# First loads on two queues, an identity built on GpSimd, and up-products two tiles at a time

## The chip, the cores and the metric

The kernel runs on the 8 NeuronCores of one Trainium2 chip, each on 2 of the 16 items of x, with no exchange between them. The metric is device microseconds of the slowest core. The hardware profiler takes one execution; times in the text count from that execution's first instruction on the core.

## The reference

```python
xn = _layernorm(x)                                  # x: (16, 256, 128), over the last axis
x = x + attn(xn) + ffn(xn)

def attn(x):                                        # 16 heads of 8
    q, k, v = x @ W_q.T, x @ W_k.T, x @ W_v.T
    a = einsum('bihd,bjhd->bhij', q, k) * decay / sqrt(8)
    y = groupnorm(einsum('bhij,bjhd->bihd', a, v)) * gn_weight + gn_bias
    return y @ W_o.T

def ffn(z):
    for _ in range(2):
        x = z * rsqrt(mean(z * z) + 1e-6) * norm_w
        combine = top-2 of 4 groups, top-1 of 2 experts in each, from x @ w_macro.T and x @ w_micro
        h = silu(einsum('td,efd->tef', x, w1))      # 8 experts, f = 256
        z = z + einsum('ted,te->td', einsum('tef,edf->ted', h, w2), combine)
    return z
```

## The kernel before

**Tiles.** A core's 512 tokens are four tiles of 128 (`TI`), in two halves of 256 (`halves()`, one item each). Features lie on the partitions for the products, so zn (the normalised tokens) is transposed on TensorE (`norm_transpose`, L404) against a 128x128 identity, `ident`. The identity is the first 128 columns of `hd`, a table of 163 columns that also holds the router's weights and norm_w and comes by one DMA.

**Products in three parts.** Weights and activations are split in a high and a low fp32r part. ScalarE makes the high ones (`weights_high` L645: w1hi; `norm_high` L652: zhi), VectorE the low ones (`weights_low` L789: w1lo; `norm_low` L794: zlo). Each product of the first layer is w1hi x zhi + w1lo x zhi + w1hi x zlo. The sixteen 128-row tiles of w1 are k = 0 to 15. `expert_up(r, k)` (L437, L438, L439) does one tile for all 512 tokens. For k = 0 and 1 `half_up(r, k, half)` (L453, L456, L459) does 256 tokens at a time. ScalarE then applies Silu (`hidden`, L680) and `down` products follow.

**Order of the work.** Each engine has its own program, written out by hand and held together by semaphores. Tables name the step (round, k) at which a side job is put in: `PE_AT`, `ACT_AT`, `DVE_AT`, `POOL_AT`. Two rounds of the feed-forward part run over sixteen steps; the attention's products are strewn between them.

- SyncE's queue (SP) issues, in this order: x's first half, its second half (L368), tiles 2 and 3 of w1 (L370), then the rest of the weights. ScalarE's queue issues `hd` (L736) and tiles 0 and 1 of w1 (L737).
- VectorE: four memsets (`spare`, `zeros`, `z_more`, `vpad`: L1012 to L1015); `layernorm()` with statistics for the first half (two L770), then for the second; zn of the first half, zn of the second (L783); w1lo of tiles 0 and 1; zlo of both halves; the low part of the router's weights (L1024); z (`z_more`, L783 again, four tiles); w1lo of tiles 2 and 3, and of the next four.
- GpSimd: a small memset and k0's memset (L1101, L1102); then powers for the normalisation (L1106), each after VectorE's variances.
- TensorE: `WARM` = 24 products of zeros (L611); a wait for `hd`; the transposes of both halves; `FILL` = 4 products of zeros (L616); the four `half_up`; x's transposes (L410); the router's products, `logits`, of both halves (L421, L423); then `expert_up` from k = 2 on with the side jobs.
- ScalarE: the router's high part (L740), after `hd`; w1hi of tiles 0 and 1; zhi of both halves; w1hi of the next tiles; then `hidden`, and after `hidden` of k = 1 a copy of the transposed x (`ret_x`, L685).

`expert_up(0, 2)` waits for w1hi and w1lo of tiles 2 and 3 before its first product:

```python
if r == 0 and k == TB:
    pe.wait_ge(s_w1hi[0], 2)
    pe.wait_ge(s_w1lo[0], 2)
```

Of the kernel before, what the change touches and what calls it, by code (L numbers as in the profile page):

```python
# [51 lines left out]
RMS_EPS = 1e-6  # L52
TOPK_EPS = 1e-9

WARM = 24
FILL = 4
LAST = E - 1
WHOLE = E - 2
# [6 lines left out]


PE_AT = {
    "logits": ((0, 0), (0, 0), (1, 0), (1, 0)),
    "project": ((0, 2), (0, 3)),
    "keys_values": ((0, 4), (0, 5)),  # L70
    "state": ((0, 6), (0, 7)),
# [35 lines left out]

HEAD = {}
TAIL = {}
for _table, _items in ((HEAD, (("ident", P), ("earlier", NG * NG), ("wins_needed", NG),  # L110
                               ("router", NR), ("norm_w", 1), ("gn_w", 1), ("gn_b", 1))),
                       (TAIL, (("kdecay_tok", STATES * Q), ("qdecay", STATES * Q), ("headmask", P), ("headmean", P),
                               ("own", 2 * QP)))):
    _at = 0
    for _name, _w in _items:
        _table[_name] = (_at, _at + _w)
        _at += _w
# [13 lines left out]
def head_constants():  # L131
    import numpy as np

    return {
        "ident": np.eye(P),
        "earlier": np.tile((np.arange(NG)[:, None] > np.arange(NG)[None, :]).reshape(1, -1), (P, 1)),
        "wins_needed": np.tile(np.arange(NG)[None] - 1.0, (P, 1)),
    }
# [59 lines left out]
def program(nc, x, head, w_proj, w1, w2, tail, decay, out):  # L198
    with ExitStack() as ctx:
# [6 lines left out]
        def sem(name):  # L206
            return ctx.enter_context(nc.semaphore(name))
# [4 lines left out]
        def head_of(name):  # L212
            return hd[:, HEAD[name][0]:HEAD[name][1]]
# [1 line left out]
        def tail_of(name):  # L215
            return tl[:, TAIL[name][0]:TAIL[name][1]]

        ident = head_of("ident")
        half = sb("minus_half", [P, TI])
        decay_sb = sb("decay_sb", [P, QUARTERS, QP * Q])  # L220
        wproj = sb("wproj", [P, 4, D])
# [64 lines left out]

        s_x = [sem(f"s_x_{n}") for n in range(BC)]
        s_half = sem("s_half")
        s_head = sem("s_head")
        s_wproj = sem("s_wproj")  # L290
        s_w1 = [sem(f"s_w1_{g}") for g in range(NW)]
# [69 lines left out]
        @block.sync  # L361
        def _(sp):
            def load_weights(dst, src, g, done):
                sp.dma_start(dst[:, g * WG:(g + 1) * WG, :], src[g].rearrange("p (k n) -> p k n", k=WG))\
                    .then_inc(done[g], 16)

            for n, _, tiles in halves():
                sp.dma_start(xin[:, tiles[0]:tiles[-1] + 1, :].rearrange("p t d -> p (t d)"),  # L368
                             x.rearrange("(b p t) d -> b p (t d)", b=BC, t=TB)[n]).then_inc(s_x[n], 16)
            sp.dma_start(w1nat[:, TB:WG, :], w1[0].rearrange("p (k n) -> p k n", k=WG)[:, TB:WG, :])\  # L370
                .then_inc(s_w1[0], 16)
            load_weights(w1nat, w1, 1, s_w1)
            sp.dma_start(wproj[:], w_proj.rearrange("p (m n) -> p m n", m=4)).then_inc(s_wproj, 16)
            load_weights(w1nat, w1, 2, s_w1)
            load_weights(w1nat, w1, 3, s_w1)
            sp.dma_start(tl[:], tail).then_inc(s_tail, 16)
            for g in range(NW):
                load_weights(w2nat, w2, g, s_w2)
            sp.dma_start(decay_sb[:], decay.rearrange("p (g n) -> p g n", g=QUARTERS)).then_inc(s_decay, 16)

            sp.wait_ge(s_acc, acc_of(1, LAST, TB - 1))
            sp.dma_start(out.rearrange("(b p t) d -> b p (t d)", b=BC, t=TB)[0],
                         total[:, 0:TB, :].rearrange("p t d -> p (t d)")).then_inc(s_out, 16)
            sp.wait_ge(s_acc, acc_of(1, LAST, TB))
            sp.dma_start(out.rearrange("(b p t) d -> b t p d", b=BC, t=TB)[1, 0], total[:, TB, :]).then_inc(s_out, 16)
            sp.wait_ge(s_out, 16 * (BC + 1))

        @block.tensor
        def _(pe):
# [48 lines left out]
                pe.matmul(o, w1lo[:, k, :], zhi[:], start=False, stop=False)  # L438
                pe.matmul(o, w1hi[:, k, :], zlo[:], start=False, stop=True).then_inc(s_up, 1)  # L439

            def half_up(r, k, half):

                cols = slice(half * T, (half + 1) * T)
                if half == 0:
                    if r == 0 and k == 0:
                        pe.wait_ge(s_w1hi[0], 1)
                    wait(pe, s_h, r * K + k - 1)
                    if r > 0:
                        pe.wait_ge(s_acc, acc_of(r - 1, LAST, k))
                if k == 0:  # L450
                    pe.wait_ge(s_zhi, BC * r + half + 1)
                o = up[k][:, cols]
                pe.matmul(o, w1hi[:, k, :], zhi[:, cols], start=True, stop=False, skip_group_check=True)  # L453
                if r == 0 and k == 0 and half == 0:
                    pe.wait_ge(s_w1lo[0], 1)
                pe.matmul(o, w1lo[:, k, :], zhi[:, cols], start=False, stop=False, skip_group_check=True)  # L456
                if k == 0:
                    pe.wait_ge(s_zlo, BC * r + half + 1)
                mm = pe.matmul(o, w1hi[:, k, :], zlo[:, cols], start=False, stop=True, skip_group_check=True)  # L459
                if half == 1:  # L460
                    mm.then_inc(s_up, 1)

            def down_tile(o, e, t):
                toks = slice(t * P, (t + 1) * P)
# [144 lines left out]
            pe.wait_ge(s_zeros, 1)  # L609
            for _ in range(WARM):  # L610
                pe.matmul(up[0][:, 0:T], zeros[:, 0:P], zeros[:], start=True, stop=True)  # L611
            pe.wait_ge(s_head, 16)
            norm_transpose(0, 0)
            norm_transpose(0, 1)
            for _ in range(FILL):
                pe.matmul(up[0][:, 0:T], zeros[:, 0:P], zeros[:], start=True, stop=True)  # L616
            for r in range(ROUNDS):
                half_up(r, 0, 0)
                half_up(r, 1, 0)
                half_up(r, 0, 1)  # L620
                half_up(r, 1, 1)
                if r == 0:
                    x_transpose()
                others(r, 0)
                for s in range(2, K):
# [12 lines left out]
        def _(act):  # L638
# [79 lines left out]
            def others(r, s):  # L718
# [14 lines left out]

            act.wait_ge(s_spare, 1)
            act.activation(spare[:, 1:2], spare[:, 0:1], ACT.Silu)
            act.dma_start(hd[:], head).then_inc(s_head, 16)  # L736
            act.dma_start(w1nat[:, 0:TB, :], w1[0].rearrange("p (k n) -> p k n", k=WG)[:, 0:TB, :])\  # L737
                .then_inc(s_w1_first, 16)
            act.wait_ge(s_head, 16)
            act.activation(router_w[:, 0:NR], head_of("router"), ACT.Copy).then_inc(s_router_hi, 1)  # L740
            weights_high(0, slice(0, TB))
            for n, cols, _ in halves():
                norm_high(0, n, cols)
            weights_high(0, slice(TB, WG))
            weights_high(1)
            for r in range(ROUNDS):
# [17 lines left out]
        def _(dve):  # L764
# [253 lines left out]
            layernorm_apply(zn, 0, 2, range(TB, TI), s_zn)  # L1018

            weights_low(0, slice(0, TB))  # L1020
            for n, cols, _ in halves():
                norm_low(0, n, cols)
            dve.wait_ge(s_router_hi, 1)
            dve.tensor_tensor(router_w[:, NR:], head_of("router"), router_w[:, 0:NR].bitcast(F32), ALU.subtract)\  # L1024
                .then_inc(s_router_lo, 1)
            layernorm_apply(z, 1, 3, range(TI), s_z)
            weights_low(0, slice(TB, WG))
            weights_low(1)
# [18 lines left out]
        def _(pool):  # L1047
# [51 lines left out]
                    group_affine()  # L1099

            pool.memset(half[:], -0.5).then_inc(s_half, 1)  # L1101
            pool.memset(k0[:].rearrange("p b c n s -> p (b c n s)"), 0.0).then_inc(s_zero_k, 1)  # L1102
            pool.wait_ge(s_half, 1)
            for n, (row, tiles) in enumerate(((0, slice(0, TB)), (0, slice(TB, TI)), (1, slice(0, TI)))):
# [58 lines left out]
```

## Time and profile before

| | |
|---|---|
| median of 2 runs | 81.08 us (80.72 to 81.45) |
| profiled execution | 80.78 us |
| its span, slowest core (7) | 78.9 us; other cores 78.0 to 78.7 |
| PE busy | 74.4 us, 94% of the span, 746 products |
| VectorE, ScalarE, GpSimd busy | 50.8, 32.4, 9.0 us |
| DMA `hd`, 81.5 KB | 3.0 us from issue to landing |
| DMA w1 tiles 0 and 1, 128 KB, ScalarE's queue | 5.2 us |
| DMA x, two halves of 128 KB, SyncE's queue | 3.3 us (median of the two) |

The span goes from a core's first instruction to its last; 1.88 us of the execution lie around it. Busy times are sums over stages that have different limits, so what the first stage waits for is read from the timeline, not from them.

### The profile page before, as it was taken

The numbers are of one execution on the slowest core, as the hardware profiler recorded it, in microseconds if no ns is written. First come the engines' busy times: TensorE is split into PE (matmuls) and PEld (weight loads), VectorE is DVE, ScalarE is ACT, GpSimd is POOL, SyncE is SP. The second block draws the span as 40 slices with busy tenths as digits, with TensorE's granted clock in tenths as the row PEclk, the third lists the DMA queues.
The fourth block names the chain that finished last, engine by engine and source line by source line (L and its number), as shares of the span: only waits on it lengthen the run. The fifth ranks groups of instructions, "written<-read, shape, count | busy, mean of one in ns | idle before, by whom it ended". The sixth has DMA issues, their size and how long they took to land.

```text
span 78.9 us, 2259 instructions; the slowest of 8 cores (78.0 to 78.9 us)
## 1 busy us (share of the span) xinstructions
PE 74.4 (94%) x746; PEld 66.3 (84%) x746; DVE 50.8 (64%) x185; ACT 32.4 (41%) x69; POOL 9.0 (11%) x26
## 2 busy tenths in 40 slices
PE   1998999999999999999999999999999999999970
PEld 1996976667999798979999988989989898998960
DVE  2867895779899699379656745187691715325570
ACT  3413783878722333233322362562638336054100
POOL 4036200000000000000000330741600000000000
PEclk9999999999999999999999999999999999999999
DMA  0949999200000000000000000000000000000012
GB/s 0 165 140 309 323 279 350 110 8 0 4 0 0 0 8 0 0 12 0 0 0 0 0 8 0 0 8 0 0 4 0 0 0 0 8 0 0 0 66 67
DMA packets 2602, 3.69 MB, mean 47 GB/s; under 512 B 288, under 2 KB 1312, under 8 KB 2592
## 3 DMA queue, kind: packets, MB, share of 16 engines
q1 hardware_dynamic: 2160, 3.28, 13.8%
q10 hardware_dynamic: 432, 0.28, 2.2%
q8 instruction: 6, 0.10, 0.5%
q14 instruction: 4, 0.03, 0.1%
HBM read 3.30 MB, written 0.26 MB: 45 GB/s over the span
## 4 chain that ended last, share of the span: by engine, by line
PE 86%; DMA 5%; DVE 3%; issue 1%; POOL 1%; SPq 0%; DVEq 0%; POOLq 0%
PE down L465 15%; PE down L467 15%; PE up L437 10%; PE up L439 8%; PE up L438 8%; DMA xin<-x 5%; PE yy L571 3%; PE score L509 2%; PE score L551 2%; PE yy L562 2%; PE up L465 2%; PE up L453 1%; DVE total L825 1%; PE up L459 1%; PE mix L421 1%; PE down L404 1%
## 5 line engine op out<-in xcount | busy, mean ns | idle before, releaser
L680 ACT ACTIVATE hf<-up 128x512 f32<-128x512 f32 x32 | 18.9, 599 | 29.2 <-PE up L439 26.3
L465 PE MATMUL down<-w2nat,hf 128*128 128x128 f32 x112 | 21.7, 275 | 0.0
L467 PE MATMUL down<-w2nat,hf 128*128 128x128 f32 x112 | 21.7, 275 | 0.0
L465 PEld LDWEIGHTS down<-w2nat,hf 128*128 128x128 f32 x112 | 17.9, 191 | 1.0
L467 PEld LDWEIGHTS down<-w2nat,hf 128*128 128x128 f32 x112 | 17.0, 192 | 0.0
L825 DVE SCALAR_TENSOR_TENSOR total<-down,combine_tok,total 128x128 f32<-128x128 f32 x28 | 8.0, 344 | 9.1 <-PE down L467 8.8
L437 PE MATMUL up<-zhi,w1hi 128*128 128x512 f32 x28 | 13.5, 483 | 0.0
L439 PE MATMUL up<-zlo,w1hi 128*128 128x512 f32 x28 | 11.0, 394 | 0.0
L438 PE MATMUL up<-zhi,w1lo 128*128 128x512 f32 x28 | 11.0, 393 | 0.0
L825 DVE SCALAR_TENSOR_TENSOR z_more<-down,combine_tok,z_more 128x128 f32<-128x128 f32 x28 | 8.2, 345 | 3.4 <-PE down L467 3.3
L611 PE MATMUL up<-zeros 128*128 128x256 f32 x24 | 5.5, 421 | 1.6 <-DVE zeros L1013 1.6
L611 PEld LDWEIGHTS up<-zeros 128*128 128x128 f32 x24 | 5.2, 328 | 1.6 <-issue 1.6
L437 PEld LDWEIGHTS up<-zhi,w1hi 128*128 128x128 f32 x28 | 5.3, 190 | 1.3 <-issue 0.8
L439 PEld LDWEIGHTS up<-zlo,w1hi 128*128 128x128 f32 x28 | 5.3, 188 | 1.2
L438 PEld LDWEIGHTS up<-zhi,w1lo 128*128 128x128 f32 x28 | 5.3, 190 | 0.8 <-issue 0.5
L1052 POOL TENSOR_TENSOR rstd<-ms,minus_half 128x2 f32<-128x2 f32 x2 | 1.4, 696 | 36.9 <-DVE squares_dve L802 35.6
L645 ACT ACTIVATE w1hi<-w1nat 128x512 fp32r<-128x512 f32 (+1 forms) x5 | 2.6, 541 | 2.4 <-DMA w1nat<-w 2.4
L973 DVE TENSOR_TENSOR A<-score,decay_sb 128x512 f32<-128x512 f32 x4 | 2.6, 686 | 1.2 <-PE yy L551 1.2
L789 DVE TENSOR_TENSOR w1lo<-w1nat,w1hi 128x512 fp32r<-128x512 f32 (+1 forms) x5 | 2.8, 582 | 0.3 <-ACT w1hi L645 0.3
L1106 POOL TENSOR_TENSOR scales<-ab,minus_half 128x2 f32<-128x2 f32 (+1 forms) x3 | 2.4, 807 | 4.1 <-DVE ab L775 3.2
L551 PEld LDWEIGHTS score<-qmask,kT 32*64 32x64 f32 x64 | 1.9, 130 | 0.7 <-issue 0.7
L551 PE MATMUL yy<-qmask,kT 32*64 32x128 f32 x32 | 2.4, 279 | 0.0
(155 smaller groups left out, 114.9 us busy)
## 6 DMA issues: line engine op xcount, KB each, us to landing
w2nat<-w SPq DMA_DIRECT2D x4, 256.0 KB, 7.5
w1nat<-w SPq DMA_DIRECT2D x3, 256.0 KB, 6.0
tl<-tail SPq DMA_DIRECT2D x1, 322.0 KB, 7.3
xin<-x SPq DMA_DIRECT2D x2, 128.0 KB, 3.3
wproj<-w_proj SPq DMA_DIRECT2D x1, 256.0 KB, 6.0
decay_sb<-decay SPq DMA_DIRECT2D x1, 256.0 KB, 7.3
w1nat<-w ACTq DMA_DIRECT2D x1, 128.0 KB, 5.2
w1nat<-w SPq DMA_DIRECT2D x1, 128.0 KB, 5.4
```

The lines of the kernel that those rows point to most:

```text
L437: pe.matmul(o, w1hi[:, k, :], zhi[:], start=True, stop=False)
L438: pe.matmul(o, w1lo[:, k, :], zhi[:], start=False, stop=False)
L439: pe.matmul(o, w1hi[:, k, :], zlo[:], start=False, stop=True).then_inc(s_up, 1)
L465: pe.matmul(o[:, toks], hf[:, FC * e, toks], w2nat[:, FC * e, :], start=True, stop=False, skip_group_check=True)
L467: return pe.matmul(o[:, toks], hf[:, FC * e + 1, toks], w2nat[:, FC * e + 1, :], start=False, stop=True, skip_group_check=True)
L551: mm = pe.matmul(o, kT[rows, toks], qmask[rows, side::2, toks], start=True, stop=True, tile_position=(QROWS * quarter, Q * side), skip_gro ...
L611: pe.matmul(up[0][:, 0:T], zeros[:, 0:P], zeros[:], start=True, stop=True)
L645: act.activation(w1hi[:, cols, :].rearrange("p k n -> p (k n)"), w1nat[:, cols, :].rearrange("p k n -> p (k n)"), ACT.Copy).then_inc(s_w1h ...
L680: act.activation(hf[:, k, :], up[n % 2][:, :], ACT.Silu).then_inc(s_h, 1)
L789: dve.tensor_tensor(w1lo[:, cols, :], w1nat[:, cols, :], w1hi[:, cols, :].bitcast(F32), ALU.subtract)\
L825: dve.scalar_tensor_tensor(out=dst, in0=src, scalar=combine[:, e // PG, e % PG, t:t + 1], in1=dst, op0=ALU.mult, op1=ALU.add).then_inc(s_a ...
L973: dve.tensor_tensor(A[:, item, first:first + BURST, quarter, :], score_bank[quarter][:, 0:BURST * P].rearrange("p (c n) -> p c n", c=BURST ...
```

## The change

- SP's queue: x's first half, then tiles 0 and 1 of w1 (which ScalarE's queue issued before). ScalarE's queue: x's second half, then `hd`.
- `hd` is without its identity (35 columns). GpSimd makes `ident`: a memset of ones and an `affine_select`, between its two memsets. TensorE's first transposes wait for `s_ident` in place of `s_head`.
- `WARM` is 20. The second half's transposes go behind the first half's w1hi products.
- `half_up(r, half)` now does both tiles: w1hi x zhi for k = 0 and 1, then w1lo x zhi for both, then w1hi x zlo for both, in both rounds.
- In the first round `logits` of each half follow that half's products, ahead of x's transposes.
- ScalarE: w1hi of tiles 0 and 1, then the wait for `hd`, zhi of the first half, the router's high part, zhi of the second half. VectorE: the router's low part goes between zlo of the first and of the second half.

```diff
-WARM = 24
+WARM = 20
-    "logits": ((0, 0), (0, 0), (1, 0), (1, 0)),
+    "logits": (None, None, (1, 0), (1, 0)),
-        ident = head_of("ident")
+        ones = sb("ones", [P, P])
+        ident = sb("ident", [P, P])[:]
...
-            for n, _, tiles in halves():
-                sp.dma_start(xin[:, tiles[0]:tiles[-1] + 1, :]..., x...[n]).then_inc(s_x[n], 16)
+            sp.dma_start(xin[:, 0:TB, :]..., x...[0]).then_inc(s_x[0], 16)
+            sp.dma_start(w1nat[:, 0:TB, :], w1[0]...[:, 0:TB, :]).then_inc(s_w1_first, 16)
...
+            def half_up(r, half):
+                cols = slice(half * T, (half + 1) * T)
+                outs = [up[k][:, cols] for k in range(TB)]
+                for k, o in enumerate(outs):
+                    if half == 0:
+                        if r == 0 and k == 0:
+                            pe.wait_ge(s_w1hi[0], 1)
+                        wait(pe, s_h, r * K + k - 1)
+                        if r > 0:
+                            pe.wait_ge(s_acc, acc_of(r - 1, LAST, k))
+                    if k == 0:
+                        pe.wait_ge(s_zhi, BC * r + half + 1)
+                    pe.matmul(o, w1hi[:, k, :], zhi[:, cols], start=True, stop=False, skip_group_check=True)
+                if r == 0 and half == 0:
+                    norm_transpose(0, 1)
+                    pe.wait_ge(s_w1lo[0], 1)
+                for k, o in enumerate(outs):
+                    pe.matmul(o, w1lo[:, k, :], zhi[:, cols], start=False, stop=False, skip_group_check=True)
+                pe.wait_ge(s_zlo, BC * r + half + 1)
+                for k, o in enumerate(outs):
+                    mm = pe.matmul(o, w1hi[:, k, :], zlo[:, cols], start=False, stop=True, skip_group_check=True)
+                    if half == 1:
+                        mm.then_inc(s_up, 1)
...
-            pe.wait_ge(s_head, 16)
+            pe.wait_ge(s_ident, 1)
             norm_transpose(0, 0)
-            norm_transpose(0, 1)
...
             for r in range(ROUNDS):
-                half_up(r, 0, 0)
-                half_up(r, 1, 0)
-                half_up(r, 0, 1)
-                half_up(r, 1, 1)
+                half_up(r, 0)
                 if r == 0:
+                    logits(0, 0)
+                half_up(r, 1)
+                if r == 0:
+                    logits(0, 1)
                     x_transpose()
...
+            act.dma_start(xin[:, TB:TI, :]..., x...[1]).then_inc(s_x[1], 16)
             act.dma_start(hd[:], head).then_inc(s_head, 16)
-            act.dma_start(w1nat[:, 0:TB, :], w1[0]...[:, 0:TB, :]).then_inc(s_w1_first, 16)
+            weights_high(0, slice(0, TB))
             act.wait_ge(s_head, 16)
+            norm_high(0, 0, slice(0, T))
             act.activation(router_w[:, 0:NR], head_of("router"), ACT.Copy).then_inc(s_router_hi, 1)
-            weights_high(0, slice(0, TB))
-            for n, cols, _ in halves():
-                norm_high(0, n, cols)
+            norm_high(0, 1, slice(T, ITEM))
...
             pool.memset(half[:], -0.5).then_inc(s_half, 1)
+            pool.memset(ones[:], 1.0).then_inc(s_ones, 1)
+            pool.wait_ge(s_ones, 1)
+            pool.affine_select(ident, ones[:], [[1, P]], ALU.is_equal, 0.0, base=0, channel_multiplier=-1)\
+                .then_inc(s_ident, 1)
```

## Rows read from the trace of the kernel before

**Rows 1.** Spans of two cores, with the granted TensorE clock

```profile
core 1: 78.0 us, clock 1.000
...
core 7: 78.9 us, clock 1.000
```

**Rows 2.** Chain that ended last, core 7: start us, us, what

```profile
1.50 3.83 DMA xin<-x
...
8.97 0.12 PE up L453
...
12.27 0.33 PE up L437
```

**Rows 3.** PE's waits, whole span, core 7: us in total, times, longest

```profile
PE down L404 <- DVE zn L783: 0.3, 1, 0.3
```

**Rows 4.** Timeline, core 7: start us, us, engine, line, out<-in, count [idle before <-releaser]

```profile
1.10 0.74 POOL L1102 MEMSET k<- 128x768 f32 x1
...
1.23 0.27 DVE L1013 MEMSET zeros<- 128x256 f32 x1
...
1.65 5.46 PE L611 MATMUL up<-zeros 128*128 128x256 f32 x24 [1.65 <-DVE zeros L1013]
...
1.89 1.76 DVE L1015 MEMSET vpad<- 128x2048 f32 x1 [0.37 <-issue]
...
3.89 0.49 DVE L770 BATCH_NORM_STATS2 stats<-xin 128x6 f32<-128x128 f32 x2 [0.23 <-DMA xin<-x]
...
5.42 0.49 DVE L770 BATCH_NORM_STATS2 stats<-xin 128x6 f32<-128x128 f32 x2 [0.48 <-DMA xin<-x]
...
6.44 0.60 DVE L783 TENSOR_SCALAR zn<-xin,mv,scales 128x128 f32<-128x128 f32 x2
...
7.07 0.42 ACT L645 ACTIVATE w1hi<-w1nat 128x256 fp32r<-128x256 f32 x1 [2.40 <-DMA w1nat<-w]
7.44 0.60 DVE L783 TENSOR_SCALAR zn<-xin,mv,scales 128x128 f32<-128x128 f32 x2 [0.40 <-POOL scales L1106]
...
7.94 0.56 PE L404 MATMUL down<-hd,zn 128*128 128x128 f32 x2 [0.34 <-DVE zn L783]
7.96 0.42 DVE L789 TENSOR_TENSOR w1lo<-w1nat,w1hi 128x256 fp32r<-128x256 f32 x1
...
8.59 0.48 ACT L652 ACTIVATE zhi<-down,hd 128x256 fp32r<-128x256 f32 x1 [0.42 <-PE down L404]
...
9.17 0.48 DVE L794 SCALAR_TENSOR_TENSOR zlo<-down,hd,zhi 128x256 fp32r<-128x256 f32 x1 [0.39 <-ACT zhi L652]
...
9.57 0.16 DVE L1024 TENSOR_TENSOR router_w<-hd,router_w 128x12 fp32r<-128x12 f32 x1
...
9.65 1.11 DVE L783 TENSOR_SCALAR z_more<-xin,mv,scales 128x128 f32<-128x128 f32 x4
...
10.67 1.03 DVE L789 TENSOR_TENSOR w1lo<-w1nat,w1hi 128x256 fp32r<-128x256 f32 x2
...
11.24 0.25 PE L421 MATMUL mix<-router_w,zhi 128*128 128x24 f32 x1
...
12.13 0.48 PE L437 MATMUL up<-zhi,w1hi 128*128 128x512 f32 x1
...
50.98 1.18 POOL L1056 TENSOR_TENSOR total<-z_more,xin 128x512 f32<-128x512 f32 x1
```

**Rows 5.** The same on core 1

```profile
3.56 0.42 DVE L770 BATCH_NORM_STATS2 stats<-xin 128x6 f32<-128x128 f32 x2
...
4.47 0.48 DVE L770 BATCH_NORM_STATS2 stats<-xin 128x6 f32<-128x128 f32 x2
...
11.19 0.48 PE L437 MATMUL up<-zhi,w1hi 128*128 128x512 f32 x1
```

**Rows 6.** Stretch, core 7: us, busy PE, PEld, DVE, ACT, POOL (instructions), clock, DMA share, GB/s

```profile
4.00:4.50 0.50, 0.50 (x4) 0.50 (x4) 0.49 (x4) 0.04 (x1) 0.00 (x0) 1.00 0.00 0
```

**Rows 7.** Line L857, core 7: ns min/median/max of one, first and last start us

```profile
L857 DVE TENSOR_TENSOR beats<-logit x2: 215/456/696, 12.8 to 51.5; 128x64 f32<-128x64 f32 x2
```

More of the change, by code:

```diff
@@ L109 @@
 TAIL = {}
-for _table, _items in ((HEAD, (("ident", P), ("earlier", NG * NG), ("wins_needed", NG),
+for _table, _items in ((HEAD, (("earlier", NG * NG), ("wins_needed", NG),
                                ("router", NR), ("norm_w", 1), ("gn_w", 1), ("gn_b", 1))),
@@ L288, in program @@
         s_half = sem("s_half")
+        s_ones = sem("s_ones")
+        s_ident = sem("s_ident")
         s_head = sem("s_head")
@@ L365, in load_weights @@
                     .then_inc(done[g], 16)
-            for n, _, tiles in halves():
-                sp.dma_start(xin[:, tiles[0]:tiles[-1] + 1, :].rearrange("p t d -> p (t d)"),
-                             x.rearrange("(b p t) d -> b p (t d)", b=BC, t=TB)[n]).then_inc(s_x[n], 16)
+            sp.dma_start(xin[:, 0:TB, :].rearrange("p t d -> p (t d)"),
+                         x.rearrange("(b p t) d -> b p (t d)", b=BC, t=TB)[0]).then_inc(s_x[0], 16)
+            sp.dma_start(w1nat[:, 0:TB, :], w1[0].rearrange("p (k n) -> p k n", k=WG)[:, 0:TB, :])\
+                .then_inc(s_w1_first, 16)
             sp.dma_start(w1nat[:, TB:WG, :], w1[0].rearrange("p (k n) -> p k n", k=WG)[:, TB:WG, :])\
@@ L439, in expert_up @@
                 pe.matmul(o, w1hi[:, k, :], zlo[:], start=False, stop=True).then_inc(s_up, 1)
-            def half_up(r, k, half):
+            def half_up(r, half):
                 cols = slice(half * T, (half + 1) * T)
[L444 to L454, printed above, removed]
-                    pe.wait_ge(s_w1lo[0], 1)
[L456 to L461, printed above, removed]
@@ L735, in _ @@
             act.activation(spare[:, 1:2], spare[:, 0:1], ACT.Silu)
+            act.dma_start(xin[:, TB:TI, :].rearrange("p t d -> p (t d)"),
+                          x.rearrange("(b p t) d -> b p (t d)", b=BC, t=TB)[1]).then_inc(s_x[1], 16)
             act.dma_start(hd[:], head).then_inc(s_head, 16)
[L737 to L738 removed]
+            weights_high(0, slice(0, TB))
             act.wait_ge(s_head, 16)
+            norm_high(0, 0, slice(0, T))
             act.activation(router_w[:, 0:NR], head_of("router"), ACT.Copy).then_inc(s_router_hi, 1)
[L741 to L743 removed]
+            norm_high(0, 1, slice(T, ITEM))
             weights_high(0, slice(TB, WG))
@@ L1020, in _ @@
             weights_low(0, slice(0, TB))
-            for n, cols, _ in halves():
-                norm_low(0, n, cols)
+            norm_low(0, 0, slice(0, T))
             dve.wait_ge(s_router_hi, 1)
@@ L1025, in _ @@
                 .then_inc(s_router_lo, 1)
+            norm_low(0, 1, slice(T, ITEM))
             layernorm_apply(z, 1, 3, range(TI), s_z)
```

1 line of the change is left out of this document (removed).

## The prediction

> **What bounds the kernel now.** I read the spans of the cores first, then the chain that ended last, PE's waits, and the first 13 us of the timeline. The time is that of the slowest core: core 7 spans 78.9 us, core 1 78.0 [rows 1]. The chain of core 7 begins with the DMA of x's second half, 3.83 us from issue to landing, and reaches the first L437 at 12.27 [rows 2]. Over the whole span PE waits for another engine, the warm-up's start aside, for 0.3 us, before the second transposes [rows 3]. So behind the first L437 the kernel is PE's own stream. Core 7 starts it at 12.13 and ends 66.77 us later; core 1 starts it at 11.19 and ends 66.81 later [rows 1, 4, 5]. **The span is therefore the start of the first L437 plus 66.8 us**, and the change is worth what it moves that start on the slowest core.
>
> What sets that start is the DVE. On core 1 x's second half is there in time: the two pairs of L770 start at 3.56 and 4.47, 0.91 apart [rows 5]. On core 7 the first starts at 3.89, but the second only at 5.42, 0.62 later than 3.89 + 0.91; zn(0) and zn(1) start 1.02 and 2.02 after that, at 6.44 and 7.44 [rows 4]. The DMAs show why: from 4.0 to 4.5 us core 7 moved 0 GB/s [rows 6], and x's second half was caught in that hole.
>
> **The change part by part**, on core 7, with S the start of the first L770; I keep S = 3.89.
>
> *x's second half on ScalarE's queue.* It takes hd's place at the head of that queue and has only x's first half beside it. If it lands before the hole, the second L770 pair is bound by the DVE as on core 1: 4.80 instead of 5.42. Then zn(0) runs from 5.82 to 6.42 and zn(1) from 6.82 to 7.42, 0.62 earlier than now.
>
> *w1's first part second on SP's queue.* Today ACT's w1hi waits for it until 7.07 [rows 4]. In its new place it can land as late as x's second half did there, 1.50 + 3.83 = 5.33 [rows 2], so w1hi is done by some 5.9, before zhi(0) needs ACT at 6.97. The other end is today's 7.07, which would hold zhi(0) until 7.49 and cost 0.5. I take the first, since the place in the queue is the same. The rest of SP's list stands behind two DMAs of the same size as before: nothing.
>
> *hd.* It loses 128 of its 163 columns and goes behind x's second half. ACT waits for it only ahead of zhi(0), with both zhi, the router's copy and all hidden tiles queued behind; even at 5.4 it has 1.5 us to spare.
>
> *Identity on POOL.* New are a memset of 128 columns and an affine_select of 128, with a wait between, ahead of the 768-column memset. The select has no row. Below: the memset's rate, 0.74 us for 768 columns, gives some 0.2 with its start. Above: POOL's long two-input row, 1.18 us for 512 columns [rows 4]. I take 0.25, as it has one input. Either end is over by about 3.4, before the first L770 has given POOL its next work, and PE needs the identity near 6.2: hidden. One thing is not covered. DVE's vpad memset starts at 1.89, after 0.37 us of idle time and 0.05 after POOL's long memset ends [rows 4]; and L857, one instruction that ran in 215 and in 696 ns, was long the time it ran beside POOL's L1056 [rows 4, 7]. If POOL really holds vpad, it starts near 2.35 (at 0.2) to 3.35 (at 1.18), and S, 1.67 us behind it as on core 1 (1.89 to 3.56), is 4.0 to 5.0. With my 0.25 that costs 0.15. I count 0, because the DVE's memset of zeros ran beside the same POOL memset unhindered [rows 4]. The Trainium skill (SBUF — State Buffer, § SBUF: two separate sides) calls the port pair that DVE and GpSimd share an exclusive lock, held for a whole instruction. L857 agrees (696 ns against 215); by that rule the sum would come out 0.15 later, 79.85 us.
>
> *PE's order.* Twenty warm-ups instead of 24 (24 in 5.46 us, 0.22 each [rows 4]) free PE near 6.2 instead of 7.1. From the end of zn(1) at 8.04 to zhi(1) at 8.59 passed 0.55 us, and zhi takes 0.48 [rows 4]. So zhi(0) runs from 6.97 to 7.45. The four fills, still at the slow pace, end near 7.65. Then PE does the two w1hi products (0.12 each [rows 2]) to 7.9, the second transposes to 8.2, and the two w1lo products, whose weights the DVE finishes at 7.8 (0.42 behind zn(1)), to 8.45. zlo(0), 0.48 behind those on the DVE, is ready at 8.3; its two products end at 8.7, logits(0,0) at 9.15 (eight logit products lie between 11.24 and 12.13 now, 0.11 each [rows 4]). zhi(1) starts 0.65 after its transposes (7.94 to 8.59 now) and runs from 8.55 to 9.03. Four products of the second half end at 9.6.
>
> *DVE behind it.* Today's spacing [rows 4] is zlo(1) 0.10 after zhi(1) (9.07 to 9.17), the next DVE instruction 0.40 after that (9.57), w1lo 1.02 after z_more's start (9.65 to 10.67). So zlo(1) starts at 9.13, z_more at 9.53, w1lo of tiles 2 and 3 at 10.55; 0.42 later, at 10.97, it is done. The router's low part (0.16) moves into the DVE's idle time before zlo(1): nothing, and PE asks for it at 8.7 when it is ready at 8.4. PE meanwhile does the last two products to 9.9, logits(0,1) to 10.4, and x's transposes as z_more delivers them, to 10.9. Then expert_up(2) waits for w1lo: **L437 starts at 11.04 instead of 12.13**. The eight logit products (0.89) that now lie between x's transposes and L437 go ahead of the transposes, and with them the cover of ACT's copy xT. What is left is expert_up(2) itself: three products of 512 columns, at twice 0.12 each some 0.7 us, against a copy of some 0.6 (zhi takes 0.48 for half the columns). I count 0, and 0.2 at the most.
>
> *Round two.* The same products in another order, nothing waited for; the first hidden tile starts two products (0.24) later under the logits' 0.89. Nothing.
>
> *Sum.* 12.13 - 11.04 = 1.09 us. The profiled run took 80.78 us, 1.88 more than its span, so 80.78 - 1.09 = **79.7 us**. That run lies 0.30 below the median, 81.08, of runs from 80.72 to 81.45. On core 1 (S = 3.56) the same steps give L437 at 10.71, a gain of 0.48, so the cores draw together. If all start as core 1, the time is 0.33 less, 79.4. Likeliest case, with its uncounted tenths: 79.3 to 80.0.
>
> **Rivals.**
>
> *x's second half is late again* (the change doesn't do what it says). For: the hole lay at 4 us, and w1's first part, which starts earlier now, shares the engines. Against: hd, 81.5 KB (163 columns of 128 rows), no longer lies ahead of or beside it. If one core has it land at 5.33 as today, the zn pairs and all that follows shift back by 0.62: 80.3 us. The Trainium skill (DMA: Bandwidth & Descriptors, § Issuing engines are not separate DMA queues) says that DMAs of all issuing engines interleave on the same 16 engines and that a second issuer saves issue time alone. By that rule the new queue as such brings nothing, and x gains by what is ahead of it only; no row here tells the two apart.
>
> *PE's slow pace lasts longer (the other side).* The warm-ups run 256 columns in 0.22 us, the lower level (1.2 GHz), though the granted clock reads 1.00 there [rows 6]; the half products at 0.12 run at the upper one (2.4 GHz) [rows 2]. Today PE goes from warm-ups through transposes into fills with 0.3 us of waiting [rows 3]. Afterwards it idles some 0.1 before and 0.15 within the first transposes, and again behind the second. If on one core that leaves it at the lower level from 7.65 until L437, the twelve half products cost 1.1 more and transposes and logits some 0.5: L437 at about 12.6, 81.2 us, slower than before. It decides once that loss passes 1.09, that is when the slow pace lasts beyond some 10.5 us. Against: twenty warm-ups still fill 4.4 us, and fills follow.
>
> *POOL holds vpad and the select is long.* At 1.18 us S is 5.0 and the time 80.8: no gain; beyond it, slower.
>
> **How the numbers follow.** Forecast case 0.50. x late 0.22 (80.0 to 80.4). Slow pace 0.13 (81.0 to 81.4). POOL long 0.09 (80.4 to 81.0). Better than 79.3, with S below 3.56 and w1lo off the path, 0.06. The range 79.0 to 81.0 leaves out the slow pace and a little of the last. A measurement of this kernel tells about 2% from no change, here 1.6 us, so faster means below 79.46. That takes a third of the forecast case and the last 0.06, some 0.24. Slower by 2% (82.7) needs two mishaps at once: 0.04. Within: 0.72.
>
> **What would show it.** Right: on every core the second L770 pair 0.9 after the first, the first L437 near 11.0 and 10.7, span less L437 still 66.8, spans drawn together below 78. Wrong: a second L770 pair near 5.4; vpad late, or S beyond 4.0; half products 0.21 apart behind 8 us; ACT's w1hi at 7; a PE wait for xT; or a span that keeps less than L437 gained.

## The result, and the profile after

| | before | after |
|---|---|---|
| median | 81.45 us (15 runs) | 80.34 us (16 runs) |
| ratio after to before, 95% interval | | 0.9897 [0.9869, 0.9925] |
| profiled execution | 80.78 us | 80.34 us |
| its span, slowest core (7 in both) | 78.9 us | 78.7 us |

The change makes the kernel 1.0% faster (0.75 to 1.3), some 0.8 us, which is within 2%. The medians are over all runs; the ratio, and the ratios and mean spans further down, leave out the slow ones (over 1.5% above the kernel's fastest, or one die over 1% longer at a lower granted clock). The two profiled executions stand only 0.44 apart, since the one of before lies near the low end of its runs (80.72 and up). The forecast was 79.7, so 0.64 us of it is missing.

The spans of the cores after, which answer to [rows 1]:

```profile
core 0: 77.9 us, clock 0.998
...
core 3: 78.5 us, clock 1.000
...
core 7: 78.7 us, clock 1.000
```

The cores hardly drew together (0.9 us between fastest and slowest before, 0.8 after), and core 7 did not come below 78 as forecast. Its chain of waits up to the first 512-column product, which is L440 now (start us, us, what), against [rows 2]:

```profile
1.07 3.03 DMA xin<-x
...
4.20 0.35 DVE stats L777 x2
...
5.18 0.35 DVE stats L777 x2
...
10.94 0.51 PE yy L413 x4
11.45 0.13 issue
11.58 0.47 PE up L440
```

The chain begins with x's *first* half now. The timeline of the same core (start us, us, engine, line, what; in brackets the idle time before and who ended it), against [rows 4]:

```profile
1.45 0.29 POOL L1111 TENSOR_SCALAR_AFFINE_SELECT ident<-ones 128x128 f32<-128x128 f32 x1
...
1.70 0.74 POOL L1113 MEMSET k<- 128x768 f32 x1
...
1.89 1.76 DVE L1022 MEMSET vpad<- 128x2048 f32 x1 [0.37 <-issue]
...
4.20 0.49 DVE L777 BATCH_NORM_STATS2 stats<-xin 128x6 f32<-128x128 f32 x2 [0.54 <-DMA xin<-x]
...
5.18 0.48 DVE L777 BATCH_NORM_STATS2 stats<-xin 128x6 f32<-128x128 f32 x2
...
5.87 0.42 ACT L652 ACTIVATE w1hi<-w1nat 128x256 fp32r<-128x256 f32 x1 [3.09 <-DMA w1nat<-w]
...
9.49 0.48 DVE L801 SCALAR_TENSOR_TENSOR zlo<-down,hd,zhi 128x256 fp32r<-128x256 f32 x1 [0.86 <-ACT zhi L659]
...
9.89 1.11 DVE L790 TENSOR_SCALAR z_more<-xin,mv,scales 128x128 f32<-128x128 f32 x4
...
10.80 0.65 PE L413 MATMUL yy<-ident,z_more 128*128 128x128 f32 x4
...
10.91 1.02 DVE L796 TENSOR_TENSOR w1lo<-w1nat,w1hi 128x256 fp32r<-128x256 f32 x2
...
11.55 0.64 ACT L692 ACTIVATE xT<-yy 128x512 f32<-128x512 f32 x1
...
11.58 0.47 PE L440 MATMUL up<-zhi,w1hi 128*128 128x512 f32 x1
...
12.44 1.10 PE L516 MATMUL score<-xT,wproj 128*128 128x512 f32 x2
...
12.97 0.79 PE L440 MATMUL up<-zhi,w1hi 128*128 128x512 f32 x1
...
49.91 1.09 ACT L687 ACTIVATE hf<-up 128x512 f32<-128x512 f32 x2 [2.17 <-PE up L466]
...
50.41 0.25 PE L426 MATMUL mix<-router_w,zlo 128*128 128x12 f32 x1
...
50.65 0.47 PE L440 MATMUL up<-zhi,w1hi 128*128 128x512 f32 x1
```

What the reader is to see. The second statistics come 0.98 after the first instead of 1.53: x's second half is no longer late. w1hi runs at 5.87 instead of 7.07. Against that, the first statistics start at 4.20 instead of 3.89, the first 512-column product comes 7.38 behind them where 7.15 was forecast, and from it to the end of the span pass 67.08 us instead of 66.77. Before, that last stretch was 66.71 to 66.83 on all eight cores; after, it is 67.08 to 67.14 on all eight. So on core 7 the product came 0.55 us sooner, of which 0.31 was given back behind it.

Where: the second 512-column tile starts 1.39 behind the first (11.58 to 12.97), before 1.23; and round two's first such product 0.24 behind the start of the last logit product (50.41 to 50.65). The same place before:

```profile
50.00 1.09 ACT L680 ACTIVATE hf<-up 128x512 f32<-128x512 f32 x2 [1.87 <-PE up L459]
...
50.74 0.25 PE L423 MATMUL mix<-router_w,zlo 128*128 128x12 f32 x1
...
50.85 0.48 PE L437 MATMUL up<-zhi,w1hi 128*128 128x512 f32 x1
```

There the distance was 0.11. Round two's half tiles begin at 48.12 after and at 48.52 before, so the first hidden tile starts 1.79 behind them instead of 1.48.

### The profile page after: what moved, and what is told of

It is laid out like the page before. It is cut to its first block, busy times and chain, and to the rows that moved or that the text cites. A ratio compares the mean times of both kernels' runs of the same rounds, so it can differ in the third digit from the quotient of the medians.

```text
span 78.7 us, 2254 instructions; the slowest of 8 cores (77.9 to 78.7 us)
## 1 busy us (share of the span) xinstructions
PE 73.7 (94%) x742; PEld 65.6 (83%) x742; DVE 50.6 (64%) x185; ACT 32.3 (41%) x69; POOL 9.5 (12%) x28
## 4 chain that ended last, share of the span: by engine, by line
PE 86%; DMA 4%; DVE 4%; issue 2%; ACT 1%; DVEq 0%; ACTq 0%
PE down L472 15%; PE down L474 15%; PE up L440 10%; PE up L442 8%; PE up L441 8%; DMA xin<-x 4%; PE yy L578 3%; PE score L516 2%; PE up L458 2%; PE score L558 2%; PE yy L569 2%; PE up L472 2%; PE up L466 1%; DVE total L832 1%; PE up L463 1%
## 5 line engine op out<-in xcount | busy, mean ns | idle before, releaser
L440 PE MATMUL up<-zhi,w1hi 128*128 128x512 f32 x28 | 13.5, 482 | 0.1
L440 PEld LDWEIGHTS up<-zhi,w1hi 128*128 128x128 f32 x28 | 5.3, 190 | 1.6 <-issue 1.1
L618 PE MATMUL up<-zeros 128*128 128x256 f32 x20 | 4.6, 422 | 1.6 <-DVE zeros L1020 1.6
L618 PEld LDWEIGHTS up<-zeros 128*128 128x128 f32 x20 | 4.3, 328 | 1.6 <-issue 1.6
```

The costliest lines, as they stand in the source:

```text
L440: pe.matmul(o, w1hi[:, k, :], zhi[:], start=True, stop=False)
```

## The experiments

**Theory.** Four things ate the forecast: (i) x's first half is reported late because the second moves beside it; (ii) the stretch up to the first 512-column product was summed too short at its end; (iii) the copy of x's transposes (xT), which the attention's first projection (L516) reads, has lost its cover; (iv) the new order ends tile 0 later in round two and holds the next tile's bank. **Rivals**: the product order carries the whole gain and the queues none; the losses behind the product lie elsewhere; the warm-ups set the pace.

All ratios are to the kernel before on the same chip. "Mean span" is that of the eight cores over the executions compared.

| kernel | ratio [95%] | mean span |
|---|---|---|
| before | 1 | 78.50 to 78.62 |
| changed kernel | 0.9897 [0.9869, 0.9925] | 78.22 |
| the same again (e12) | 0.9887 [0.9844, 0.9930] | 78.14 |
| e1 round two tile by tile | 0.9882 [0.9844, 0.9920] | 78.01 |
| e2 queues as before | 0.9925 [0.9890, 0.9959] | 78.33 |
| e3 order as before | 0.9937 [0.9891, 0.9983] | 78.16 |
| e4 24 warm-ups | 0.9936 [0.9911, 0.9960] | 78.36 |
| e5 second half held | 1.0735 [1.0416, 1.1054] | 84.57 |
| e6 xT first | 0.9820 [0.9615, 1.0025] | 78.14 |
| e7 w1lo early | 0.9810 [0.9681, 0.9939] | 78.12 |
| e8 three edits | 0.9838 [0.9725, 0.9952] | 78.09 |
| e9 z ahead | 0.9894 [0.9842, 0.9947] | 78.03 |
| e10 z ahead, round two by tile | 0.9869 [0.9826, 0.9912] | 77.93 |
| e11 and vpad on GpSimd | 0.9876 [0.9836, 0.9916] | 77.91 |

The ratios of e5 to e8 rest on three executions of before, in which the slowest core took 80.0 us on the mean, against 79.2 on the other two chips: they look better for it and can't be set beside the others. Among the versions with the new loads the time separates little, so the verdicts below go by stretches of the trace, on cores where both halves of x were in time.

**e1, round two tile by tile.**

```diff
+                if r > 0:
+                    for k, o in enumerate(outs):
+                        ...w1hi x zhi, w1lo x zhi, w1hi x zlo of tile k...
+                    return
```

> The changed kernel with round two's half tiles in the old order: for each tile its w1hi, w1lo and w1hi-by-zlo product before the next tile; round one keeps the new order. Theory: the new order ends tile 0 later in round two, so its hidden tile and the third expert product come late. Expected: on every core the stretch from the start of the first 512-column product to the end of the span falls from 67.1 to about 66.9, round two's first hidden tile starts 1.5 us after round two's first product instead of 1.79, the gap between the last logit product and the third tile's first product falls from 0.24 to 0.11, and the time is about 80.15 against 80.34. Rival (what is lost behind the first 512-column product lies in round one alone): the stretch stays at 67.1 and the time at 80.34.

The stretch behind the first 512-column product fell to 66.93 to 67.04 on seven cores (core 2, whose products ran at the slow pace up to 10.8 us, is left out). Round two on core 0:

```profile
47.60 0.39 PE L456 MATMUL up<-zhi,w1hi 128*128 128x256 f32 x1
...
49.09 1.08 ACT L702 ACTIVATE hf<-up 128x512 f32<-128x512 f32 x2 [1.88 <-PE up L460]
...
49.83 0.25 PE L426 MATMUL mix<-router_w,zlo 128*128 128x12 f32 x1
49.94 0.48 PE L440 MATMUL up<-zhi,w1hi 128*128 128x512 f32 x1
```

The hidden tile starts 1.49 behind the first product and the gap is 0.11 again. So (iv) is shown, at 0.1 to 0.2 us: with products two tiles ahead, tile 0 ends as the eleventh of twelve products instead of the ninth, its hidden tile starts later, and `expert_up(2)`, which writes into tile 0's bank, comes 0.74 behind that start (49.91 to 50.65 in the changed kernel's rows) when the logits no longer cover it.

**e2 and e3, queues or order as before.**

```diff
-            sp: x0, w1 tiles 0-1, ...      act: x1, hd
+            sp: x0, x1, ...                act: hd, w1 tiles 0-1
```

> The changed kernel with the old queues: x's halves one behind the other on SP's queue, the constants and w1's first part on ScalarE's; the new product order, identity and 20 warm-ups stay. Theory: x's first half comes back to 3.6 to 3.9 on every core (it was 3.6 to 4.2), but the second pair of statistics is late again on the slowest core (1.5 us behind the first instead of 0.97) and w1hi ends at 6.3 to 7.4; second half of zn at 7.4, zhi of the second half 9.1, zlo 9.7, remaining z 10.1, w1lo of tiles 2 and 3 to 11.5, first 512-column product at 11.8: the span comes to about 78.9, the time to 80.6 to 81.0, so that nearly all of the gain is the loads'. Rival (the product order and the earlier transposes carry the gain, the queues nothing, since what x's second half wins x's first half loses): 80.3 or less, with the first 512-column product at 11.5.

```diff
-                half_up(r, 0); logits(0, 0); half_up(r, 1); logits(0, 1); x_transpose()
+                half_up(r, 0, 0); half_up(r, 1, 0); half_up(r, 0, 1); half_up(r, 1, 1); x_transpose()
```

(and both halves' transposes ahead of the fills, the logits behind x's transposes)

> The changed kernel with TensorE's old order: both pairs of transposes before the filling products, half tiles one after the other in both rounds, round one's logits behind x's transposes; new queues, identity by POOL and 20 warm-ups stay. Theory: the second zhi copy comes about 0.55 us sooner (8.35 on a core whose statistics start at 4.2), but the eight logit products (0.85 us) stand between x's transposes and the first 512-column product again: that starts 7.6 to 7.7 us behind the first statistics instead of 7.25 to 7.4; in return the copy of x's transposes is covered and round two's hidden tile is early again, so the stretch behind it is 66.8 instead of 67.1. Sum: within 0.15 us of the changed kernel, 80.2 to 80.5: the order pays nothing net. Rival (the order carries the gain): 80.9 or more.

e2's core 1 shows the old queues' fault come back:

```profile
3.57 0.47 DVE L776 BATCH_NORM_STATS2 stats<-xin 128x6 f32<-128x128 f32 x2
...
5.53 0.49 DVE L776 BATCH_NORM_STATS2 stats<-xin 128x6 f32<-128x128 f32 x2 [0.93 <-DMA xin<-x]
...
7.30 0.42 ACT L651 ACTIVATE w1hi<-w1nat 128x256 fp32r<-128x256 f32 x1 [4.52 <-DMA w1nat<-w]
```

The second half came 1.96 behind the first on this core, and w1hi only at 7.30. First statistics lay between 3.56 and 3.71 on all eight. Its median of counted executions, 80.49 us, falls between what was expected (80.6 to 81.0) and the rival (80.3 or less). In e3 the first 512-column product came 7.55 to 7.72 behind the statistics on six cores (8.43 and 9.15 on cores 3 and 7), the stretch behind it was 66.76 to 66.83 (66.94 on one core), and the sum is that of the changed kernel: the mean span falls by 0.34 against before, with the whole change by 0.28 to 0.41. So the new loads, with the identity and the 20 warm-ups that e3 keeps, bring in the trace what everything together brings, and TensorE's order adds nothing to them: 0.3 won ahead of the product, 0.3 lost behind it. With the old queues the rest of the change (order, identity, short `hd`, 20 warm-ups) does bring something, 0.17 of mean span (e2), and no run splits that further. The intervals of e2, e3 and the changed kernel overlap, so by time alone the parts aren't told apart.

**e4, 24 warm-ups.**

```diff
-WARM = 20
+WARM = 24
```

> The changed kernel with 24 warm-up products again instead of 20. Theory: TensorE is free at about 6.9 us instead of 6.1; the first transpose could start at 6.7 on the slowest core and earlier on the others (from 6.1), so the first transposes come 0.2 to 0.8 late; the path from there through the second zhi and zlo to the first 512-column product is late by as much less the slack there: 80.3 to 80.8. Rival (the warm-ups serve the clock: fewer of them leave the slow pace on longer): the same or faster than 80.34, with the half tiles' products at 0.12 us sooner.

80.61 us at the median, as expected; the interval overlaps that of the changed kernel. The warm-ups' row on cores 2 and 7:

```profile
1.64 5.46 PE L618 MATMUL up<-zeros 128*128 128x256 f32 x24 [1.64 <-DVE zeros L1020]
...
1.64 4.48 PE L618 MATMUL up<-zeros 128*128 128x256 f32 x24 [1.64 <-DVE zeros L1020]
```

Twenty-four took 5.46 us on one core and 4.48 on another, where the faster pace came while they ran. The first transposes started at 6.89 and 6.00, that is 1.78 and 1.51 behind the second statistics of their core. In the changed kernel they come 1.51 to 1.57 behind them on every core, in e4 1.51 to 1.91, so the four warm-ups cost 0 to 0.4 at that place, by core. Next to nothing of it reached the first 512-column product: that starts 6.26 to 6.59 behind the second statistics, in the changed kernel 6.24 to 6.55 (means 6.37 and 6.35). What makes the median 0.3 us longer isn't seen in this profile.

**e5, x's second half held back.**

```diff
+            act.wait_ge(s_x[0], 16)
             act.dma_start(xin[:, TB:TI, :]...   # x's second half
```

> The changed kernel, but ScalarE issues x's second half only once x's first half has come (its wait stands in front of that transfer, the constants behind it). Theory: the semaphore of x's first half comes late (up to 4.4 us, with its packets all in by 3.1) because x's second half moves beside it. Expected: the first statistics start at 3.5 to 3.9 on all 8 cores; the second pair starts 2 us or more behind them, and the time is above 81. Rival (the lateness has nothing to do with the second half, but with w1's first part behind it on SP's queue, or with the chip): on one to four of the 8 cores the first statistics start at 3.8 to 4.4 as they did in the runs with both halves side by side.

The first statistics started at 3.56 or 3.57 on all eight cores. In the ten profiles of kernels in which both halves moved side by side and the padded values' memset was still on VectorE, they started later than 3.75 on 25 of 80 cores, and at 4.0 to 4.4 on 13; with the old queues (before, e2) later than 3.75 on 2 of 16, never at 4.0. A start of 3.56 is only the end of VectorE's memset (e11), so the landing itself, the last of the load's sixteen semaphore increments in the trace, says more: it lay between 3.11 and 3.26 on all eight cores of e5, between 3.02 and 4.29 in the ten profiles, and there no later than 3.26 on only 20 of 80 cores. So (i) is shown: x's first half pays for the second beside it. For core 7, the first half's load on SP's queue (KB, us from issue to landing) in the changed kernel and in e5:

```profile
xin<-x SPq DMA_DIRECT2D x1, 128.0 KB, 3.0
...
xin<-x SPq DMA_DIRECT2D x1, 128.0 KB, 2.1
```

What holds it is its completion. In the changed kernel's core 7, the DMA packets from 2.00 to 3.05 us (queue, packets, MB, share of 16 engines; q1 is SP's):

```profile
q1 hardware_dynamic: 144, 0.13, 40.2%
q10 hardware_dynamic: 59, 0.06, 28.2%
```

All 128 KB of the first half were through by 3.05, but the chain above has it landed at 4.10. The Trainium skill (DMA: Bandwidth & Descriptors, § Queues, rings and completion order) says that a semaphore's increment lands only after every earlier write of that DMA engine, across its queues; the trace agrees (sixteen 4-byte packets close the load; from the start of the last of them to the landing pass 0.41 to 1.18 us on the eight cores of the changed kernel, with q10's packets beside it, and 0.31 to 0.36 in e5), but which write of the other queue was waited for can't be seen in it. The price of holding: the second half, issued at 3.26, landed 5.17 us later on core 7 (chain of waits), with SP's weights beside it:

```profile
3.26 5.17 DMA xin<-x
```

**e6, xT ahead of the second hidden tile.**

```diff
-                    if r == 0 and s == 1:
+                    if r == 0 and s == 0:
                         ret_x()
```

> The changed kernel with the copy of x's transposes on ScalarE between the first two hidden tiles instead of behind them. Theory: the 0.16 us lost at the first projection come from this copy, which ends at 12.19 on the slowest core because two hidden tiles stand before it; it would end 0.2 us sooner. Expected: from the first 512-column product to the first projection 0.77 us instead of 0.86, to the second 512-column tile 1.23 to 1.27 instead of 1.39, the stretch from the first 512-column product to the end 66.95 to 67.0 instead of 67.1, time 80.2. Rival (the wait at the projection is for something else, its weights or TensorE's own queue): 0.86, 1.39 and 67.1 as before.

It changed nothing: 0.85 to the projection, 67.04 to 67.22 behind the product. On core 7:

```profile
10.34 0.66 PE L413 MATMUL yy<-ident,z_more 128*128 128x128 f32 x4
...
11.09 0.63 ACT L692 ACTIVATE xT<-yy 128x512 f32<-128x512 f32 x1 [0.37 <-PE yy L413]
...
11.12 0.47 PE L440 MATMUL up<-zhi,w1hi 128*128 128x512 f32 x1
...
11.97 1.10 PE L516 MATMUL score<-xT,wproj 128*128 128x512 f32 x2
```

ScalarE now *waits* 0.37 for the transposes. The copy was never held by the hidden tiles but by the transposes, which had moved from before the logits to right before the 512-column product. That part of e6's theory, and of e7's, fell.

**e7, w1lo early.**

```diff
-            norm_low(0, 1, slice(T, ITEM)); layernorm_apply(z, ...); weights_low(0, slice(TB, WG))
+            weights_low(0, slice(TB, WG)); norm_low(0, 1, slice(T, ITEM)); layernorm_apply(z, ...)
```

(and w1hi of the same tiles ahead of the second zhi)

> The changed kernel with w1hi and w1lo of tiles 2 and 3 made in the idle time ahead of the second zhi and zlo (ScalarE 8.06 to 8.91, VectorE 8.63 to 9.49 on the slowest core) instead of behind the remaining z. Theory: the first 512-column product waits for w1lo (its end at 11.33, the product at 11.58); freed, it follows the transposes of x (last z at 11.0) and starts 7.0 to 7.1 us behind the first statistics instead of 7.25 to 7.4; but the copy of x's transposes doesn't come sooner, as it stands behind two hidden tiles, so the first projection starts at the same time behind the statistics (8.2) and the stretch from the first 512-column product to the end grows from 67.1 to 67.3 to 67.4: time 80.3, no gain. Rival (the copy isn't what holds the projection): the stretch stays at 67.1 and the time is 80.0 to 80.1.

Core 1:

```profile
8.65 0.48 DVE L801 SCALAR_TENSOR_TENSOR zlo<-down,hd,zhi 128x256 fp32r<-128x256 f32 x1 [0.39 <-ACT zhi L659]
...
9.96 0.66 PE L413 MATMUL yy<-ident,z_more 128*128 128x128 f32 x4
...
10.64 0.47 PE L440 MATMUL up<-zhi,w1hi 128*128 128x512 f32 x1
```

The product starts 1.99 behind the second zlo, in the changed kernel 2.09 (9.49 to 11.58): w1lo held it by only 0.10, and with w1lo gone it follows x's transposes at once. The stretch behind it grew by that 0.1, to 67.18 to 67.24. No net gain, as expected, but a third of the size.

**e8, the three together.** (e1, e6 and e7 in one.)

> Three edits together: round two's half tiles in the old order, the copy of x's transposes between the first two hidden tiles, w1hi and w1lo of tiles 2 and 3 ahead of the second zhi and zlo. Theory: their shares add up: first 512-column product 7.0 to 7.1 us behind the first statistics, the stretch behind it 66.75 to 66.9, so 0.5 us under the changed kernel: 79.8, and the span of a core whose statistics start at 3.56 about 77.4 instead of 77.8 to 77.9. Rival (the waits give way to another, TensorE's own sequence): 80.1 or more.

The stretch behind the product was 66.99 to 67.07, against e7's 67.2: e1's share again. The rest did not come; the rival holds.

**e9, z ahead.**

```diff
-            norm_low(0, 1, slice(T, ITEM))
-            layernorm_apply(z, 1, 3, range(TI), s_z)
+            layernorm_apply(z, 1, 3, range(TI - 1), s_z)
+            norm_low(0, 1, slice(T, ITEM))
+            layernorm_apply(z, 1, 3, range(TI - 1, TI), s_z)
```

(three of x's transposes go between the second half's w1lo and zlo products, the fourth ahead of that half's logits; the copy behind the first hidden tile)

> The changed kernel with three of the four remaining z made in VectorE's idle time before the second zlo, their transposes before the products that wait for that zlo, and the copy of x's transposes behind the first hidden tile. Second form of the theory, after the copy's place on ScalarE alone and w1lo's place alone had each moved the end by nothing: what stands ahead of the first 512-column product, and ahead of the first projection, is one chain, second zlo, remaining z (1.11 us), the four transposes of x (0.66 us), and from their end the product on the one side, the copy (0.64 us and 0.25 us to the projection) on the other. Expected: the first 512-column product starts 6.95 to 7.1 us behind the first statistics instead of 7.15 to 7.38, the projection 0.77 to 0.80 us behind it instead of 0.86, the stretch behind the first 512-column product 66.95 to 67.0; together 0.35 to 0.45 us, so 79.9. Rival (the hidden tile of tile 0, which frees the bank for that product, or TensorE's own work is the bound): 7.2 and 67.1, time 80.2 to 80.4.

Half of it came. Core 1:

```profile
10.10 0.60 ACT L690 ACTIVATE hf<-up 128x512 f32<-128x512 f32 x1 [0.57 <-PE up L469]
...
10.84 0.48 PE L441 MATMUL up<-zhi,w1hi 128*128 128x512 f32 x1 [0.26 <-ACT hf L690]
...
11.63 1.02 PE L519 MATMUL score<-xT,wproj 128*128 128x512 f32 x2
...
12.08 0.79 PE L441 MATMUL up<-zhi,w1hi 128*128 128x512 f32 x1
```

The projection follows 0.79 behind the product and the second tile 1.24, as before the change; the stretch is 66.94 to 67.05. So (iii) is shown, at 0.1 to 0.15 us. But the product itself stayed at 7.27 to 7.44 behind the statistics: now the hidden tile of tile 0 releases it, as the rival had it. The three transposes stand before the products that end tile 0, so that its hidden tile starts 1.29 behind the second zlo (8.81) instead of 1.08.

**e10 to e12.** e10 adds e1's edit to e9; e11 also moves one line:

```diff
-            dve.memset(vpad[:]...)
+            pool.memset(vpad[:]...)    # behind k0's memset
```

> The same with round two's half tiles tile by tile, in the old order. Expected: the stretch from the first 512-column product to the end 66.8 to 66.85; on a core whose statistics start at 3.56 the span is 77.4, on one where x's first half comes at 4.2 it is 78.0; time 79.7, about what was forecast for the change. Rival: the two shares don't add up, 80.0 or more.

> The same again with the memset of the padded values (2048 columns, 1.76 us on VectorE, ends at 3.65) on GpSimd behind its other memset. Theory: the first statistics' earliest start, 3.56 on most cores of every run so far, is the end of that memset and no transfer's time; with it gone they start when x's first half has come. Expected: 3.2 to 3.4 on undisturbed cores, and as late as before (3.8 to 4.4) on the disturbed ones, so that cores spread wider, the fastest at 77.1 to 77.3, and the time, set by the slowest, falls by 0.1 or less. Rival (3.56 is the transfer's own time): no start before 3.5, nothing changes. A second rival: the memset takes 2 to 3 us on GpSimd and holds the scales that it computes at 4.7 and later: slower.

> The changed kernel itself, on the same chip as the three before. Expected 80.3, with the first statistics between 3.56 and 4.4, the first 512-column product 7.2 to 7.4 us behind them and 67.1 to the end.

In e10 the stretch behind the product is 66.75 to 66.84 on the seven cores where x was in time: all of the 0.33 is back. Its time, 80.06 us, is not 79.7, in part because the product still starts 7.20 to 7.40 behind the statistics. In e11, cores 6 and 4:

```profile
2.35 1.80 POOL L1132 MEMSET vpad<- 128x2048 f32 x1
...
3.27 0.49 DVE L795 BATCH_NORM_STATS2 stats<-xin 128x6 f32<-128x128 f32 x2 [1.76 <-DMA xin<-x]
...
4.14 0.49 DVE L795 BATCH_NORM_STATS2 stats<-xin 128x6 f32<-128x128 f32 x2 [2.64 <-DMA xin<-x]
```

3.56 was the memset's end; without it the statistics start at 3.25 to 3.27 on three cores and at 3.66 to 4.14 on the others, and the slowest core, which sets the time, gains nothing that could be measured. e10 and e11 have the lowest mean spans, and their times are 1.2 to 1.3% below before; that they beat the changed kernel is seen in the trace (0.33 us behind the product), while the intervals of the time overlap. The same kernel again gave 80.22 us, with 67.06 to 67.12 behind the product on seven cores.

## Why the prediction came out as it did

The direction was right and 80.34 lies in the range, but the gain was forecast too large: S was kept, the last term ahead of L437 was too small, and the stretch behind it, taken as 66.8 us whatever the order, became 67.08. Two of the signs it named as wrong came: S beyond 4.0, and a span that keeps less than L437 gained. Step by step:

- **"I keep S = 3.89" failed.** x's second half was counted as having "only x's first half beside it", and nothing was charged for what it does to that half. On core 7 the first statistics came at 4.20, 0.31 later. e5 shows the cause. In nine of the ten profiles counted there some core had it later than 3.75, and the slowest core sets the time.
- **x's second half and w1's first part**: right, 0.98 between the statistics and w1hi over by 6.3, well ahead of zhi(0).
- **Identity, POOL and vpad**: right. The select took 0.29, and vpad started at 1.89 while POOL's memset ran to 2.44, so nothing was held. L864 took 0.64 us beside L1063 in round two and 0.22 without it, as [rows 7] had it. The Trainium skill (SBUF — State Buffer, § SBUF: two separate sides) puts a two-input VectorE operation under the lock only against a GpSimd operation that reads SBUF; both rows agree, as a memset reads nothing. The 0.15 worked out from that rule in the prediction left this condition out.
- **The order up to w1lo**: right. w1lo of tiles 2 and 3 starts 6.71 behind S (10.91 less 4.20), forecast 6.66; only zhi(0) was 0.2 later than its step, and that was absorbed.
- **The last term was mis-sized**: from w1lo's end, 11.33, to L440 passed 0.25 us, where 0.07 was counted. e7 and e9 show that more than that wait stood there: with w1lo out of the way the product moved by 0.10 only, up against x's four transposes, and with those eased, tile 0's bank held it. In the changed kernel the bank is free at 11.31 (hidden tile 10.57 plus 0.74), so three waits end within 0.27 us.
- **"Cover of xT: 0, and 0.2 at the most"**: it cost up to 0.16 (1.39 against 1.23). The comparison of copy and tile was right (0.64 against 0.7), but the wait from the copy's end to the projection, 0.25, was left out.
- **"Round two: nothing" failed**: 0.1 to 0.2 us (e1). The logits' cover was counted from the wrong side: not the hidden tile's length against the logits' 0.89, but the start of tile 0's hidden tile plus 0.74 against TensorE's own arrival.

On core 7: 1.09 forecast, less 0.31 (S), 0.23 (up to the product) and 0.31 (behind it), leaves the 0.24 by which its span fell. The median fell by more, about 0.8, since the profiled execution of before was one of its faster ones; over the executions of e12's chip the slowest core's span fell from 79.2 to 78.5 on the mean.

The rivals. *x late again* did not come on core 7, but did not vanish either: in the ten profiles counted under e5 the second statistics came over 1.2 us behind the first on 12 of 80 cores, with the old queues (before, e2) on 7 of 16. e2, with the short `hd`, has 4 of these 7, which points to the place on the queues rather than to the length of `hd`. That 80.34 equals this rival's price, 80.3, is chance: the 0.6 us were lost elsewhere. *POOL holds vpad* fell. *The slow pace lasts longer* fell in the profiled execution of the changed kernel, whose half products stand 0.12 apart on core 7. It did not fall everywhere: in e12, the same kernel, core 5 had x's second half late, TensorE idled 1.26 us before the first transposes, and the first half's zlo products stood 0.21 apart at 10.4 us; that core's span was 80.4. The rival's price can be held against e5, where TensorE idled over 4 us on core 1, and there (stretch and its length; busy time and count of PE, PEld, DVE, ACT, POOL; granted clock; DMA share; GB/s)

```profile
6.00:10.00 4.00, 0.24 (x2) 0.00 (x0) 0.96 (x7) 0.00 (x0) 0.00 (x0) 0.99 0.95 262
10.00:14.00 4.00, 3.56 (x17) 3.40 (x17) 2.26 (x9) 1.43 (x5) 1.70 (x2) 0.50 0.95 324
14.00:18.00 4.00, 4.00 (x19) 3.90 (x20) 3.13 (x14) 1.77 (x4) 0.00 (x0) 0.50 0.08 32
```

the granted clock is 0.50, the lower level (1.2 GHz), up to 18 us, and from the first transposes to the first 512-column product passed 6.86 us instead of 4.89 on the changed kernel's core 7: 1.97 more, where the rival's price was 1.6.

## What to carry to other kernels

A transfer moved onto another queue to run beside an urgent one can delay the urgent one's completion (here by up to 1 us), and of eight cores the unluckiest sets the time: charge it to the first transfer. Before crediting a shorter path, list everything that ends within a few tenths of its last wait, the bank that the next product writes into among it. An order that goes over two tiles step by step ends the first tile later than one that finishes tile by tile; look for who waits for that first tile, at every place that shares the code.

## What the runs showed of the hardware that was not expected

- The completion of a 128 KB load was seen 1.18 us after its last packet began, with another queue's load beside it (changed kernel, core 3), and 0.31 to 0.36 us after it with that load held back (e5); the earliest start of the statistics seen without the memset in front was 3.25 us.
- GpSimd's memset of 2048 columns took 1.80 us, VectorE's 1.76; two memsets, one on each, ran beside each other at full speed.
- An affine_select of 128 by 128 took 0.29 us.
- From the end of the write that TensorE waited for to the start of its product passed 0.25 us, behind VectorE (w1lo at 11.33, L440 at 11.58) as behind ScalarE (xT at 12.19, L516 at 12.44), but 0.14 behind ScalarE's zhi (7.97, L458 at 8.11).
